# Gathers without an index limit, and edge loads on two queues, in a two-layer graph network kernel

## Chip, cores and metric

One core of a Trainium2 chip runs the kernel. The metric is device time in microseconds (us) for one execution; the kernel before has a median of 1371.82 us over three runs (1371.17 to 1372.31).

## What is computed

There are 100,000 nodes with 32 features (`x`) and 25,000 directed edges (`src`, `dst`), sorted by `dst`. Two layers follow each other, each with a residual and a layer norm over the features:

```python
msg = concat([x[dst], x[src] - x[dst]])               # layer 0, for each edge
m   = relu(relu(relu(msg @ W1 + b1) @ W2 + b2) @ W3 + b3) @ W4 + b4
x   = layernorm(x + segment_sum(m, dst) / maximum(count(dst), 1))

deg   = segment_sum(edge_weight, dst)                 # layer 1, Chebyshev, three terms
w_hat = -dinv[dst] * edge_weight * dinv[src]          # dinv = rsqrt(deg), or 0 where deg is 0
prop  = lambda v: segment_sum(w_hat[:, None] * v[src], dst)
Tx1   = prop(x);  Tx2 = 2 * prop(Tx1) - x
x     = layernorm(x + relu(x @ W[0] + Tx1 @ W[1] + Tx2 @ W[2] + b))
```

`prop` reads a row of a node only where that node has an incoming edge itself: everywhere else `dinv` is 0.

## The kernel before

**Layout.** The 25,000 edges stand as 128 partitions times T = 196 slots, each partition a run of 196 neighbours in `dst` order. The last partition holds 108 edges; the index arrays are filled with a value PAD beyond the last node first, so that the rest of that partition points nowhere. Work on edges goes in 14 chunks of C = 14 slots. LOOPS = 7 loops take two chunks each, one for each half of a double buffer.

**Three kinds of gather and one scatter, all on GpSimd (POOL).** An indirect DMA takes one index in each partition, thus moves up to 128 rows of 32 floats.
- x stage: for each slot one gather of `x[dst]` and one of `x[src]` into `x_ring` (2 x 196). TensorE, ScalarE (ACT) and VectorE (DVE) run the four matrix products, the segment sums by a scan, and the layer norm (`chunk_A` on each engine), and leave `T1`, the row times `dinv`, for each slot.
- y1 and y2 stages: `T1` is stored to a table in DRAM with one row for each slot (`y1_by_slot`, `y2_by_slot`), and each slot gathers the row of its source (196 each, into `y_ring`). Which slot of the table holds a source's row is found by comparing each source with all of `dst` (`compare`, `count`, done in the x stage); the result is `slot_i`. Where a source has no incoming edge, `slot_i` is made larger than the table.
- scatter stage: the finished rows go to `out` (196 scatters).

All of them carry a limit: a register with the largest index allowed (`top_node`, `top_slot`), and `oob_is_err=False`, so that an index over it moves no row. The rings are set to zero once at the start, since what is not moved leaves the old content. Edges whose source has no row also get the weight zero (`w_eff`).

```python
nc.gpsimd.indirect_dma_start(
    out=ring, out_offset=None, in_=table,
    in_offset=bass.IndirectOffsetOnAxis(ap=idx[:, s, k:k + 1], axis=0),
    bounds_check=top, oob_is_err=False).then_inc(done, 16)
```

Nodes whose edges go over the border of two partitions ("joints") are finished apart: their row is put into the y table by one more indirect DMA (`put_joints`, L477) once the last chunk's sums are carried across partitions.

**Dense work.** All 100,000 rows of the graph also need the part that has no edges. It goes in 13 blocks of 60 rows a partition and a tail, beside the y stages, on DVE, ACT and TensorE, with loads and stores on SP (`both`, `dense_*`).

**Order.** Each engine has its own program, in the order in which it stands, and engines wait on counters.
- SP (L332 to L384): waits for four memsets (`v_pad`), then issues the loads of dst, src (counted by `s_nodes`), then weights of the edges, dst one row up, and the neighbours left and right (`s_edges`), each as one DMA for partitions 0 to 126 and one for the last; then 32 loads of the layers' weights, the first block of x, and the stores of the y1 table.
- POOL (L453 to L506): waits for `s_nodes`, copies the indices of the first two chunks into `di_ring` and `si_ring` (L461, L462), and gathers. Before chunk c it waits until ACT has laid out that chunk's indices (`a_idx`) and has read the ring buffer (`a_xd`, set by `keep_x`, L796). Between the tables it waits for the stores (`s_y1`, `s_y2`) and the joint rows (`v_j1`, `v_j2`), puts the joint rows, waits until they have landed, then copies the first y indices (L497) and gathers.
- DVE starts on the edges when `s_nodes` and `s_edges` are complete (L1022), and needs the layers' weights at L1136.

Of the kernel before, what the change touches and what calls it, by code (L numbers as in the profile page):

```python
# [41 lines left out]
def build(nc, x, src, dst, edge_weight, W1, b1, W2, b2, W3, b3, W4, b4, Wc, bc, out):  # L42
# [23 lines left out]
    with ctx:  # L66
# [9 lines left out]
        src_i = sb("src_i", [P, T], I32)  # L76
        w = sb("w", [P, T])
# [24 lines left out]
        w_eff = sb("w_eff", [P, T])  # L102
# [122 lines left out]
        v_rings = sem("v_rings")  # L225
# [96 lines left out]
        NODE_DMAS, EDGE_DMAS = 4, 6  # L322
# [4 lines left out]
        def _(sp):  # L327
            def edge_rows(a, s0, n, m):
                return a[s0:s0 + n * T].rearrange("(p t) -> p t", t=T)[:, 0:m] if n > 1 else \
                    a[s0:s0 + m].rearrange("(p t) -> p t", p=1)  # L330
# [11 lines left out]
            sp.dma_start(dst_up[1:P, :], edge_rows(dst, 0, FULL, T)).then_inc(s_edges, 16)  # L342
            with nc.allow_non_contiguous_dma(reason="one neighbour for each partition"):
                sp.dma_start(dst_x[1:P, 0:1], edge_rows(dst, 0, FULL, T)[:, T - 1:T]).then_inc(s_edges, 16)  # L344
                sp.dma_start(dst_x[0:FULL - 1, T + 1:T + 2],  # L345
                             edge_rows(dst, T, FULL - 1, T)[:, 0:1]).then_inc(s_edges, 16)
# [1216 lines left out]
```

## Time and profile before

| | |
|---|---|
| median of three runs | 1371.82 us |
| profiled execution, its own time | 1374.21 us |
| its span | 1372.4 us |
| busy: POOL | 1009.6 us, 74% |
| busy: DVE | 809.6 us, 59% |
| busy: TensorE (PE) | 541.0 us, 39% |
| busy: ACT | 308.6 us, 22% |
| HBM, read and written | 36 GB/s over the span |

Busy time is what an engine spent inside its instructions. Waiting, register work and the gaps between instructions are not in it, so an engine with 74% can still be the one that everything waits for. A gap that the profile can give to no other engine is called "issue". For an indirect DMA the busy time on POOL is the time in which POOL makes it ready; the rows move afterwards, and their arrival is told apart, as "to landing".

### The profile page before, as it was taken

How to read it: one execution, taken by the hardware profiler on the slowest of the kernel's cores; microseconds unless marked ns; L12 is line 12 of the kernel's file. 1: busy time of each engine (PE TensorE's matmuls, PEld its weight loads, DVE VectorE, ACT ScalarE, POOL GpSimd, SP SyncE). 2: the span in 40 equal slices, each digit the busy share in tenths (PEclk: the TensorE clock that was granted, in tenths of full speed). 3: DMA queues.
4: the chain of work that ended last, by engine and by line, in shares of the span. 5: the costliest groups of instructions: out<-in, count | busy, mean ns of one | idle time of the engine just before them, and what ended most of it. 6: DMA issues, size and time to landing. Idle time of an engine off the chain costs nothing.

```text
span 1372.4 us, 11941 instructions
## 1 busy us (share of the span) xinstructions
PE 541.0 (39%) x2429; PEld 400.9 (29%) x2429; DVE 809.6 (59%) x2056; ACT 308.6 (22%) x572; POOL 1009.6 (74%) x994
## 2 busy tenths in 40 slices
PE   0276444555455545422231322222221366455410
PEld 0144222333332332321221222222221266455400
DVE  4678556665565557577777774666764465333420
ACT  0133222222222221222222221222221122111100
POOL 4777777777777777277777775777777777777775
PEclk9988777767777777656565555565555555555555
DMA  1100000000000001121221221111110000000000
GB/s 25 48 14 13 19 20 19 20 19 20 19 19 13 19 19 31 37 74 67 74 74 45 74 74 37 61 60 60 60 33 32 4 10 11 11 11 11 11 11 9
DMA packets 43828, 44.16 MB, mean 32 GB/s; under 512 B 26257, under 2 KB 40458, under 8 KB 43786
## 3 DMA queue, kind: packets, MB, share of 16 engines
q1 hardware_dynamic: 12298, 32.89, 6.5%
q0 software_dynamic: 31488, 10.89, 4.8%
q14 instruction: 37, 0.30, 0.1%
q8 instruction: 5, 0.08, 0.0%
HBM read 26.52 MB, written 22.48 MB: 36 GB/s over the span
## 4 chain that ended last, share of the span: by engine, by line
POOL 64%; issue 22%; DMA 4%; DVE 3%; PE 3%; SPq 3%; POOLq 0%; ACT 0%; DVEq 0%; ACTq 0%
POOL x_ring L447 26%; POOL y_ring L447 25%; POOL out_dram L517 13%; DMA brow<-in_L_gnn_b_dram 2%; DMA y_ring<-y_by_slot,si_ring 2%; PE bank L717 1%; SPq L354 1%; PE bank L707 0%; PE bank L588 0%; DVE sc_in L1200 0%; DVE sc_out L1119 0%; SPq L344 0%; SPq L345 0%; DMA y_by_slot<-j_y,j_i 0%; SPq L339 0%
## 5 line engine op out<-in xcount | busy, mean ns | idle before, releaser
L447 POOL DMA_INDIRECT y_ring<-y_by_slot,si_ring x392 | 392.7, 1002 | 123.9 <-issue 123.3
L447 POOL DMA_INDIRECT x_ring<-in_x_dram,si_ring x196 | 210.4, 1073 | 59.7 <-issue 59.4
L447 POOL DMA_INDIRECT x_ring<-in_x_dram,di_ring x196 | 200.9, 1025 | 60.6 <-issue 60.6
L517 POOL DMA_INDIRECT out_dram<-o_ring,di_ring x196 | 200.2, 1022 | 61.1 <-issue 60.5
L1105 DVE TENSOR_SCALAR_CACHE_REDUCE hits<-bank,src 128x196 f32<-128x196 f32 x196 | 82.1, 419 | 167.2 <-PE bank L564 162.8
L671 PE MATMUL bank<-ident,x1d 128*128 128x128 f32 x196 | 43.0, 375 | 271.8 <-DVE x1d L1187 271.8
L671 PEld LDWEIGHTS bank<-ident,x1d 128*128 128x128 f32 x196 | 34.2, 198 | 275.1 <-issue 258.5
L717 PE MATMUL bank<-wf,ZT 128*128 128x32 f32 x392 | 87.9, 392 | 29.7 <-ACT ZT L942 29.7
L717 PEld LDWEIGHTS bank<-wf,ZT 128*128 128x128 f32 x392 | 88.1, 332 | 35.2 <-ACT ZT L942 35.2
L573 PE MATMUL bank<-ident,x_ring 128*128 128x128 f32 x98 | 27.6, 429 | 158.9 <-DMA x_ring<-in_x_dram,si_ring 153.9
L1107 DVE TENSOR_SCALAR_CACHE_REDUCE hits<-bank,src 128x196 f32<-128x196 f32 x196 | 81.9, 418 | 0.2
L687 PEld LDWEIGHTS bank<-wd,x1T 128*128 128x128 f32 x392 | 80.6, 284 | 4.0
L687 PE MATMUL bank<-wd,x1T 128*128 128x128 f32 x392 | 79.2, 367 | 0.0
L564 PE MATMUL bank<-d_delta,leT 128*128 128x196 f16 x392 | 63.9, 299 | 35.4 <-DVE hits L1107 35.4
L573 PEld LDWEIGHTS bank<-ident,x_ring 128*128 128x128 f32 x98 | 17.1, 213 | 172.7 <-DMA x_ring<-in_x_dram,si_ring 123.7
L595 PE MATMUL bank<-h,w3s 128*128 128x512 f32 (+1 forms) x112 | 65.0, 715 | 1.1 <-ACT h L771 0.2
L1094 DVE TENSOR_SCALAR_CACHE_REDUCE le<-d_first,src 128x128 f16<-128x128 f32 x200 | 60.8, 342 | 0.0
L1501 DVE TENSOR_SCALAR di_ring<-scat_i 128x14 int32 (+1 forms) x14 | 2.5, 179 | 97.0 <-SPq L434 96.8
L1198 DVE COPY si_ring<-slot_i 128x14 int32 (+1 forms) x24 | 4.4, 185 | 92.8 <-DMA y_ring<-y_by_slot,si_ring 92.8
L752 ACT COPY leT<-bank 128x256 f16<-128x256 f16 x98 | 36.2, 369 | 100.5 <-PE bank L555 100.1
L1231 DVE SCALAR_TENSOR_TENSOR rd<-bank,x1d 128x512 f32<-128x512 f32 (+2 forms) x53 | 33.5, 651 | 42.1 <-PE bank L687 41.2
L758 ACT COPY xT<-bank 128x512 f32<-128x512 f32 (+1 forms) x28 | 14.9, 533 | 177.5 <-PE bank L573 177.5
(238 smaller groups left out, 1385.2 us busy)
## 6 DMA issues: line engine op xcount, KB each, us to landing
xin<-in_x_dram SPq DMA_DIRECT2D x13, 960.0 KB
out_dram<-od SPq DMA_DIRECT2D x13, 960.0 KB
y_by_slot<-T SPq DMA_DIRECT2D x28, 224.0 KB, 1.9
y_ring<-y_by_slot,si_ring POOLq DMA_INDIRECT x392
x_ring<-in_x_dram,di_ring POOLq DMA_INDIRECT x196, 2.4
x_ring<-in_x_dram,si_ring POOLq DMA_INDIRECT x196, 2.4
out_dram<-o_ring,di_ring POOLq DMA_INDIRECT x196, 2.1
brow<-in_L_gnn_b_dram SPq DMA_DIRECT2D x1, 192.0 KB
```

The source lines that it names most:

```text
L447: nc.gpsimd.indirect_dma_start(out=ring, out_offset=None, in_=table, in_offset=bass.IndirectOffsetOnAxis(ap=idx[:, s, k:k + 1], axis=0), b ...
L517: nc.gpsimd.indirect_dma_start(out=out[:, :], out_offset=bass.IndirectOffsetOnAxis(ap=di_ring[:, s, k:k + 1], axis=0), in_=o_ring[:, s, k, ...
L564: ins = pe.matmul(dq_ps[:, j * T:(j + 1) * T], leT[:, b, j * P:(j + 1) * P], d_delta[:, part, :], start=(part == 0), stop=(part == 1))
L573: ins = pe.transpose(xT_ps[:, q * P:(q + 1) * P], x_ring[:, s, t:t + 2, :].rearrange("p a b -> p (a b)"), ident[:, :])
L595: ins = pe.matmul(h3_ps[:, 0:n], w3s[:, g, :], h2[:, g, 0:n], start=(g == 0), stop=(g == 1))
L671: ins = pe.transpose(x1T_ps[b % 2][:, g * P:g * P + pn], x1d[0:pn, r:r + 4, :].rearrange("p a b -> p (a b)"), ident[0:pn, 0:pn])
L687: ins = pe.matmul(hd_ps[b % 2][0:pn, g * P:(g + 1) * P], x1T[:, b % 2, g * P:g * P + pn], wd[:, :], start=False, stop=(g == n - 1), skip_g ...
L717: ins = pe.matmul(hf_ps[:, t * D:(t + 1) * D], ZT[:, b % 2, g * P:(g + 1) * P], wf[:, :], start=True, stop=True)
L752: nc.scalar.copy(leT[:, b, :], leT16_ps[:, 0:2 * P]).then_inc(a_leT, 1)
L1094: ins = dve.tensor_scalar(le[:, b, j, :], d_first[:, :], src4[:, bass.ds(t, 1)], 0.0, ALU.is_le, ALU.add, accum_out=above[:, bass.ds(t, 1)])
L1105: dve.tensor_scalar(hits[:, 2 * j, :], dq_ps[:, j * T:(j + 1) * T], src4[:, bass.ds(t, 1)], 0.0, ALU.is_le, ALU.add, accum_out=below[:, ba ...
L1107: ins = dve.tensor_scalar(hits[:, 2 * j + 1, :], dq_ps[:, j * T:(j + 1) * T], src4[:, bass.ds(t, 1)], 0.0, ALU.is_equal, ALU.add, accum_ou ...
```

## The change

- The gathers of x and of y are issued without the limit; the scatters, the puts of joint rows and the one gather of joint rows keep it. For x, both index arrays are held down to the last node by DVE first (`dst_row`, `src_row`). For y, each table has 128 rows more, which SP fills with zeros; an edge whose source has no row gets the index of a zero row, one for each partition. The rings are no longer set to zero, and `w_eff` goes.
- The loads of dst, src, edge weights and neighbours are split into partitions 0 to 111, 112 to 126 and 127. dst is issued after the first memset, on SP; src after the second, on ACT, with a counter of its own (`s_srcs`); the others follow on SP.
- POOL copies the first y indices before it waits for the stores and puts the joint rows; for that it waits until the gathers before have landed, as `si_ring` is still read by them.

```diff
-        y1_dram = nc.dram_tensor("y1_by_slot", [P * T, D], F32, kind="Internal").ap()
+        y1_dram = nc.dram_tensor("y1_by_slot", [P * T + P, D], F32, kind="Internal").ap()
...
+        SPREAD = 112
+        NODE_DMAS, EDGE_DMAS = 3, 10
...
         def _(sp):
+            sp.wait_ge(v_pad, 1)
+            sp.dma_start(dst_x[0:SPREAD, 1:T + 1], edge_rows(dst, 0, SPREAD, T)).then_inc(s_nodes, 16)
+            sp.dma_start(dst_x[SPREAD:FULL, 1:T + 1],
+                         edge_rows(dst, SPREAD * T, FULL - SPREAD, T)).then_inc(s_nodes, 16)
+            sp.dma_start(dst_x[FULL:P, 1:REM + 1], edge_rows(dst, FULL * T, 1, REM)).then_inc(s_nodes, 16)
             sp.sem_inc(o_od, OFF)
             sp.sem_inc(o_sc, OFF)
             sp.wait_ge(v_pad, 4)
-            sp.dma_start(dst_x[0:FULL, 1:T + 1], edge_rows(dst, 0, FULL, T)).then_inc(s_nodes, 16)
-            sp.dma_start(dst_x[FULL:P, 1:REM + 1], edge_rows(dst, FULL * T, 1, REM)).then_inc(s_nodes, 16)
-            sp.dma_start(src_i[0:FULL, :], edge_rows(src, 0, FULL, T)).then_inc(s_nodes, 16)
-            sp.dma_start(src_i[FULL:P, 0:REM], edge_rows(src, FULL * T, 1, REM)).then_inc(s_nodes, 16)
-            sp.dma_start(w[0:FULL, :], edge_rows(edge_weight, 0, FULL, T)).then_inc(s_edges, 16)
+            sp.dma_start(w[0:SPREAD, :], edge_rows(edge_weight, 0, SPREAD, T)).then_inc(s_edges, 16)
+            sp.dma_start(w[SPREAD:FULL, :],
+                         edge_rows(edge_weight, SPREAD * T, FULL - SPREAD, T)).then_inc(s_edges, 16)
...
             sp.dma_start(xin[:, :, :], x_d[:, 0:R, :]).then_inc(s_xin, 16)
+            sp.wait_ge(v_zero, 1)
+            sp.dma_start(y1_dram[P * T:P * T + P, :], zeros[:, 0:D]).then_inc(s_zero, 16)
+            sp.dma_start(y2_dram[P * T:P * T + P, :], zeros[:, 0:D]).then_inc(s_zero, 16)
...
-            def rows(s, ring, table, idx, k, top, done):
+            def rows(s, ring, table, idx, k, done):
                 nc.gpsimd.indirect_dma_start(
                     out=ring, out_offset=None, in_=table,
-                    in_offset=bass.IndirectOffsetOnAxis(ap=idx[:, s, k:k + 1], axis=0),
-                    bounds_check=top, oob_is_err=False).then_inc(done, 16)
+                    in_offset=bass.IndirectOffsetOnAxis(ap=idx[:, s, k:k + 1], axis=0)).then_inc(done, 16)
...
             pool.wait_ge(s_nodes, 16 * NODE_DMAS)
-            pool.wait_ge(v_rings, 2)
+            pool.wait_ge(s_srcs, 16 * NODE_DMAS)
...
                 if stage == 0:
                     pool.wait_ge(v_slot, 1)
+                    for s in range(2):
+                        for v in range(2):
+                            pool.wait_ge(s_gx[s][v], LOOPS * (64 * PAIRS[v]))
+                    nc.gpsimd.tensor_copy(si_ring[:, :, :], two(slot_i[:, 0:C2])).then_inc(p_idx, 1)
+                    pool.wait_ge(s_zero, 16 * 2)
                     pool.wait_ge(s_y1, 16 * 2 * LOOPS)
                     pool.wait_ge(v_j1, 1)
                     put_joints(y1_dram, j_y1, s_j1)
                 else:
+                    for s in range(2):
+                        pool.wait_ge(s_gy[s], 16 * C * LOOPS)
+                    nc.gpsimd.tensor_copy(si_ring[:, :, :], two(slot_i[:, 0:C2])).then_inc(p_idx, 1)
                     pool.wait_ge(s_y2, 16 * 2 * LOOPS)
...
-                nc.gpsimd.tensor_copy(si_ring[:, :, :], two(slot_i[:, 0:C2])).then_inc(p_idx, 1)
                 pool.wait_ge(p_idx, 3 + stage)
...
         def _(act):
+            act.wait_ge(v_pad, 2)
+            act.dma_start(src_i[0:SPREAD, :], edge_rows(src, 0, SPREAD, T)).then_inc(s_srcs, 16)
+            act.dma_start(src_i[SPREAD:FULL, :],
+                          edge_rows(src, SPREAD * T, FULL - SPREAD, T)).then_inc(s_srcs, 16)
+            act.dma_start(src_i[FULL:P, 0:REM], edge_rows(src, FULL * T, 1, REM)).then_inc(s_srcs, 16)
...
+            act.wait_ge(v_row, 2)
             act.wait_ge(v_deg, 1)
...
-                nc.scalar.copy(di_ring[:, s, :], dst_x[:, bass.ds(c * C + 1, C)])
-                nc.scalar.copy(si_ring[:, s, :], src_i[:, bass.ds(c * C, C)]).then_inc(a_idx, 1)
+                nc.scalar.copy(di_ring[:, s, :], dst_row[:, bass.ds(c * C, C)])
+                nc.scalar.copy(si_ring[:, s, :], src_row[:, bass.ds(c * C, C)]).then_inc(a_idx, 1)
...
-            dve.memset(x_ring[:, :, :, :], 0.0).then_inc(v_rings, 1)
-            dve.memset(y_ring[:, :, :, :], 0.0).then_inc(v_rings, 1)
...
+            dve.wait_ge(s_srcs, 16 * NODE_DMAS)
+            dve.tensor_scalar(dst_row[:, :], dst_x[:, 1:T + 1], float(N - 1), None, ALU.min).then_inc(v_row, 1)
+            dve.tensor_scalar(src_row[:, :], src_i[:, :], float(N - 1), None, ALU.min).then_inc(v_row, 1)
...
+            dve.tensor_scalar(zero_at[:, :], tmp[:, 0:1], float(P * T), None, ALU.add)
+            dve.tensor_scalar(zero_off[:, :], tmp[:, 0:1], float(P * T + T + 1), None, ALU.add)
...
-            at.done(dve.tensor_tensor(w_eff[:, :], w[:, :], tmp[:, :], ALU.mult))
-            at.link(dve.tensor_scalar(below[:, :], below[:, :], float(BIG - T - 1), None, ALU.add))
-            dve.scalar_tensor_tensor(out=slot_i[:, :], in0=tmp[:, :], scalar=-float(BIG), in1=below[:, :],
-                                     op0=ALU.mult, op1=ALU.add).then_inc(v_slot, 1)
+            at.link(dve.scalar_tensor_tensor(out=below[:, :], in0=below[:, :], scalar=zero_off[:, 0:1], in1=tmp[:, :],
+                                             op0=ALU.subtract, op1=ALU.mult))
+            dve.tensor_scalar(slot_i[:, :], below[:, :], zero_at[:, 0:1], None, ALU.add).then_inc(v_slot, 1)
...
-            at.done(dve.tensor_copy(w_ps, w_eff[:, :]))
+            at.done(dve.tensor_copy(w_ps, w[:, :]))
```

## Rows read from the trace of the kernel before

**Rows 1.** Page, chain that ended last: shares of the span by engine and by line.

```profile
POOL 64%; issue 22%; DMA 4%; DVE 3%; PE 3%; SPq 3%; POOLq 0%; ACT 0%; DVEq 0%; ACTq 0%
POOL x_ring L447 26%; POOL y_ring L447 25%; POOL out_dram L517 13%; DMA brow<-in_L_gnn_b_dram 2%; DMA y_ring<-y_by_slot,si_ring 2%; PE bank L717 1%; SPq L354 1%; PE bank L707 0%; PE bank L588 0%; DVE sc_in L1200 0%; DVE sc_out L1119 0%; SPq L344 0%; SPq L345 0%; DMA y_by_slot<-j_y,j_i 0%; SPq L339 0%
```

**Rows 2.** Groups of POOL: count, busy us, mean ns, idle before, releaser.

```profile
L447 POOL DMA_INDIRECT y_ring<-y_by_slot,si_ring x392 | 392.7, 1002 | 123.9 <-issue 123.3 <-DVE sc_in L1200 0.3 <-DVE si_ring L1198 0.3
L447 POOL DMA_INDIRECT x_ring<-in_x_dram,si_ring x196 | 210.4, 1073 | 59.7 <-issue 59.4 <-ACT X L796 0.3
L447 POOL DMA_INDIRECT x_ring<-in_x_dram,di_ring x196 | 200.9, 1025 | 60.6 <-issue 60.6
L517 POOL DMA_INDIRECT out_dram<-o_ring,di_ring x196 | 200.2, 1022 | 61.1 <-issue 60.5 <-DVE di_ring L1501 0.3 <-DVE o_ring L1187 0.3
```

**Rows 3.** Windows: length, busy us (instructions) of PE, PEld, DVE, ACT, POOL, clock, DMA.

```profile
87.00:160.00 73.00, 44.60 (x210) 26.11 (x208) 56.64 (x259) 24.13 (x53) 56.56 (x55) 0.83 0.09 16
160.00:233.00 73.00, 39.55 (x166) 23.25 (x166) 44.89 (x199) 19.04 (x44) 56.55 (x55) 0.73 0.10 19
...
573.00:831.00 258.00, 70.33 (x343) 62.93 (x343) 182.49 (x161) 63.90 (x82) 195.98 (x196) 0.59 0.19 64
...
843.00:1101.00 258.00, 71.55 (x358) 64.09 (x359) 160.91 (x166) 61.12 (x87) 196.71 (x196) 0.58 0.13 44
```

**Rows 4.** Timeline of the first 17 us: start, us, engine, line; idle before, releaser.

```profile
1.08 0.22 DVE L992 MEMSET src_i<- 128x196 int32 x1
...
1.75 0.35 SPq L336 DMA_DIRECT2D dst_x<-in_dst_dram  x1
...
2.68 1.15 SPq L338 DMA_DIRECT2D src_i<-in_src_dram  x1
...
3.88 4.25 SPq L339 DMA_DIRECT2D src_i<-in_src_dram  x1
...
12.95 0.20 POOL L461 COPY di_ring<-dst_x 128x28 int32<-128x28 int32 x1 [11.35 <-DMA src_i<-in_src_dram]
...
14.46 1.20 POOL L447 DMA_INDIRECT x_ring<-in_x_dram,di_ring  x1 [1.16 <-issue]
```

**Rows 5.** DMA issues: count, KB each, median us to landing.

```profile
y_by_slot<-T SPq DMA_DIRECT2D x28, 224.0 KB, 1.9
```

**Rows 6.** Timeline: first edge and weight work, first ring read, first y read.

```profile
23.53 0.27 DVE L1024 TENSOR_SCALAR dst<-dst_x 128x198 f32<-128x198 int32 x1 [14.12 <-DMA dst_x<-in_dst_dram]
...
62.02 0.29 DVE L1137 TENSOR_TENSOR w1s<-w1s,w1b 128x128 f32<-128x128 f32 x1 [3.04 <-DMA brow<-in_L_gnn_b_dram]
...
80.86 0.57 ACT L796 COPY X<-x_ring 128x448 f32<-128x448 f32 x1
...
593.16 0.94 DVE L1200 TENSOR_TENSOR sc_in<-y_ring,bank 128x448 f32<-128x448 f32 x1
```

**Rows 7.** Timeline, from the last x gather to the first y gather.

```profile
543.83 1.00 POOL L447 DMA_INDIRECT x_ring<-in_x_dram,si_ring  x1 [0.30 <-issue]
546.37 0.90 PE L573 MATMUL bank<-ident,x_ring 128*128 128x128 f32 x3 [7.44 <-DMA x_ring<-in_x_dram,si_ring]
...
569.99 1.02 POOL L477 DMA_INDIRECT y_by_slot<-j_y,j_i  x1 [25.16 <-DVE j_y L1402]
...
572.19 0.20 POOL L497 COPY si_ring<-slot_i 128x28 int32<-128x28 int32 x1 [1.19 <-DMA y_by_slot<-j_y,j_i]
...
573.42 1.07 POOL L447 DMA_INDIRECT y_ring<-y_by_slot,si_ring  x1 [1.03 <-issue]
```

**Rows 8.** Timeline of POOL and DVE, from the last y1 gather to the second put.

```profile
829.28 1.00 POOL L447 DMA_INDIRECT y_ring<-y_by_slot,si_ring  x1 [0.30 <-issue]
831.53 0.91 DVE L1200 TENSOR_TENSOR sc_in<-y_ring,bank 128x448 f32<-128x448 f32 x1 [9.87 <-DMA y_ring<-y_by_slot,si_ring]
...
839.15 0.19 DVE L1430 TENSOR_TENSOR j_y<-j_row,j_sq 128x32 f32<-128x32 f32 x1 [2.31 <-DMA j_row<-y_by_slot,j_i]
...
839.62 1.02 POOL L477 DMA_INDIRECT y_by_slot<-j_y,j_i  x1 [1.77 <-DVE j_y L1430]
```

More of the change, by code:

```diff
@@ L76, in build @@
         src_i = sb("src_i", [P, T], I32)
+        dst_row = sb("dst_row", [P, T], I32)
+        src_row = sb("src_row", [P, T], I32)
+        zero_at = sb("zero_at", [P, 1])
+        zero_off = sb("zero_off", [P, 1])
         w = sb("w", [P, T])
@@ L101, in build @@
         same = sb("same", [P, T])
-        w_eff = sb("w_eff", [P, T])
         tmp = sb("tmp", [P, T])
@@ L224, in build @@
         v_fill = sem("v_fill")
-        v_rings = sem("v_rings")
+        v_row = sem("v_row")
+        s_zero = sem("s_zero")
+        v_zero = sem("v_zero")
         v_scan = sem("v_scan")
@@ L320, in build, with edge_rows @@
         out_tail = out[P * R * NK:N, :].rearrange("(p r) f -> p r f", r=TAILR)
-        NODE_DMAS, EDGE_DMAS = 4, 6
+        def edge_rows(a, s0, n, m):
+            return a[s0:s0 + n * T].rearrange("(p t) -> p t", t=T)[:, 0:m] if n > 1 else \
+                a[s0:s0 + m].rearrange("(p t) -> p t", p=1)
+        SPREAD = 112
+        NODE_DMAS, EDGE_DMAS = 3, 10
         WT_DMAS = 32
@@ L335, in _ @@
             sp.wait_ge(v_pad, 4)
[L336 to L340 removed]
+            sp.dma_start(w[0:SPREAD, :], edge_rows(edge_weight, 0, SPREAD, T)).then_inc(s_edges, 16)
+            sp.dma_start(w[SPREAD:FULL, :],
+                         edge_rows(edge_weight, SPREAD * T, FULL - SPREAD, T)).then_inc(s_edges, 16)
             sp.dma_start(w[FULL:P, 0:REM], edge_rows(edge_weight, FULL * T, 1, REM)).then_inc(s_edges, 16)
[L342 removed]
+            sp.dma_start(dst_up[1:SPREAD + 1, :], edge_rows(dst, 0, SPREAD, T)).then_inc(s_edges, 16)
+            sp.dma_start(dst_up[SPREAD + 1:P, :],
+                         edge_rows(dst, SPREAD * T, FULL - SPREAD, T)).then_inc(s_edges, 16)
             with nc.allow_non_contiguous_dma(reason="one neighbour for each partition"):
[L344 to L346 removed]
+                sp.dma_start(dst_x[1:SPREAD + 1, 0:1],
+                             edge_rows(dst, 0, SPREAD, T)[:, T - 1:T]).then_inc(s_edges, 16)
+                sp.dma_start(dst_x[SPREAD + 1:P, 0:1],
+                             edge_rows(dst, SPREAD * T, FULL - SPREAD, T)[:, T - 1:T]).then_inc(s_edges, 16)
+                sp.dma_start(dst_x[0:SPREAD, T + 1:T + 2],
+                             edge_rows(dst, T, SPREAD, T)[:, 0:1]).then_inc(s_edges, 16)
+                sp.dma_start(dst_x[SPREAD:FULL - 1, T + 1:T + 2],
+                             edge_rows(dst, (SPREAD + 1) * T, FULL - 1 - SPREAD, T)[:, 0:1]).then_inc(s_edges, 16)
                 sp.dma_start(dst_x[FULL - 1:FULL, T + 1:T + 2],
@@ L471, in _ @@
                         done = s_gx[s][k // (2 * PAIRS[0])]
-                        rows(s, x_ring[:, s, k, 0:D], x[:, :], di_ring, k, top_node, done)
-                        rows(s, x_ring[:, s, k, D:2 * D], x[:, :], si_ring, k, top_node, done)
+                        rows(s, x_ring[:, s, k, 0:D], x[:, :], di_ring, k, done)
+                        rows(s, x_ring[:, s, k, D:2 * D], x[:, :], si_ring, k, done)
             def put_joints(table, rows_at_joints, done):
@@ L505, in _ @@
                         for k in range(C):
-                            rows(s, y_ring[:, s, k, :], table[:, :], si_ring, k, top_slot, s_gy[s])
+                            rows(s, y_ring[:, s, k, :], table[:, :], si_ring, k, s_gy[s])
             pool.wait_ge(s_od, 16 * (NK + 1))
@@ L1011, in _ @@
             dve.memset(ones[:, :], 1.0)
-            dve.memset(zeros[:, :], 0.0)
+            dve.memset(zeros[:, :], 0.0).then_inc(v_zero, 1)
             dve.memset(onerow[:, :], 1.0)
```

10 lines of the change are left out of this document (4 added, 6 removed).

## Prediction

> **What bounds the kernel now.** I read the chain of waits first: its two lines say that the end is set by GpSimd (POOL) for 64% of the span and by "issue" for 22%, and the lines named are L447, the row gathers, and L517, the final scatter [rows 1]. Little else is on it. Next the groups of POOL: 196 + 196 gathers of x, 392 gathers of y and 196 scatters, each about 1.00 us busy with about 0.30 us of issue before it (59.4 us over 196) [rows 2]. So POOL takes 1.304 us for each, and 980 of them are 1278 us of a span of 1372.4. Last the windows [rows 3]: in every stage POOL runs back to back (55 gathers in 73 us, 196 in 258 us), while VectorE (DVE), the next busiest, has work for 44.89 of 73 us in the steady x stage, and for 182.49 and 160.91 of 258 us in the two y stages. The kernel is therefore a string of indirect DMAs on one engine, plus the time before the first, the two turns between tables, and the tail. A gain has to shorten the string, one of its links, or a gap in it. The profiled execution took 1374.21 us, 2.4 us over the median 1371.82; the sum below is made against the former and carried over to the latter.
>
> **The start.** POOL copies its first indices when dst and src are in SBUF: at 12.95 us, and its first gather starts at 14.46, 1.51 later [rows 4]. The loads were issued on SP, one behind the other, from 1.75 us, after the last of four memsets; the two for src start at 2.68 and 3.88, and the second holds the queue for 4.25 us [rows 4]. After the change dst needs the first memset only and src the second, which starts at 1.08 and lasts 0.22; SP and ScalarE (ACT) issue three loads each. At 0.35 an issue (L336) and 0.03 from memset to issue as now, ACT's last is out at 1.33 + 3 x 0.35 = 2.4. A plain DMA of 224 KB lands 1.9 us after its issue [rows 5], so src is there at 4.3 to 4.5, POOL copies at 4.6, and with the 1.51 as now the first gather starts at about 6.1: 8.3 us earlier. Bounds: if the split into 112 and 15 partitions made each load no quicker, the 11.2 us that both took from 1.75 to 12.95 would be halved at best by the second queue: 1.3 + 5.6, a first gather at 8.4 to 9.2, a gain of 5.2; if the two queues shared what they wait for, only the earlier memset is gained, 0.4. I take 8.3, as the stalled issue in the row looks like one load that waits for another's descriptors and not like 100 KB in transfer.
>
> The Trainium skill, page "DMA: Bandwidth & Descriptors", section "Why a DMA increments its semaphore by 16 and not by 1", says how many of the 16 DMA engines a transfer uses: the largest number up to 16 that divides the outer dimension, so 127 partitions go to one engine, 112 to sixteen and 15 to fifteen. By that rule the split alone would be enough for the 8.3; without it the 5.2 would be the better guess. The hold of 4.25 us behind a load of 127 partitions goes with it.
>
> What could give the 8.3 us back is the other side of the ring. The 57th gather writes over a buffer that ACT must have read first (keep_x, L796, starting at 80.86 and 0.57 long, so done at 81.43) [rows 6]. POOL would want it at 6.1 + 56 x 1.304 = 79.1. If ACT's work stayed where it is, 2.3 us of stall there, once. But that work moves as well: it hangs on DVE, which starts on the edges at 23.53, and on the last weight load, waited for at 62.02 [rows 6]; both loads stand behind the edge loads on SP, whose issues now have no 4 us holds. I cost the cover at nothing, at 2.3 if it fails. The ring memsets that go, the clamp of both index arrays (two DVE instructions) and ACT's wait for them lie in the same stretch, before anything on the chain.
>
> **The turns between tables.** After the last x gather (543.83) POOL waits 25.16 us for the joint rows, puts them at 569.99, copies indices at 572.19 (0.20), and gathers at 573.42 [rows 7]. The copy goes ahead of that wait, into the 25 us; its own wait, for the last gathers to land, ends inside that gap too. From the put's landing (572.17) to the gather 1.25 us are left to win, less what a POOL DMA takes to start after a wait: 0.28 at the second put (839.15 + 0.19 to 839.62) [rows 8], so at most 0.97; at least the 0.20 of the copy, if loop setup fills the rest. I take 0.6; at the second turn the same: 1.2 together, bounds 0.4 and 1.9. In the second turn the copy lies in the wait for the y2 store, in POOL order after the last gather has landed.
>
> **The limit.** 784 of 980 indirect DMAs lose it; the scatters keep it. No indirect DMA in the trace goes without a limit, so its price is bounded. The gain cannot exceed 0.80 us a gather, as the shortest POOL work on 128 partitions in the rows is a copy of 0.20 [rows 7]. The loss: x gathers through si_ring mean 1073 ns, 71 above y's 1002 [rows 2]; I take +0.07 as that end. Between them, the nearest row is y against x: with 100,000 nodes and 25,000 edges a source has an incoming edge with chance 1 - exp(-0.25) = 22%, so a y gather now drops 100 of its 128 rows by this limit, an x gather none, and one of either takes 1.00 us where nothing disturbs it [rows 7, 8]. Time does not follow what the limit decides; I take 0 for it.
>
> The Trainium skill bears on it twice, with opposite answers. "DMA: Bandwidth & Descriptors", section "Latency and other measured facts", puts about 1 us of emission on any DMA issued from GpSimd: the rows' 1.00 agrees, and an estimate by it is that a gather without limit costs the same, which is the sum as I have it. "SBUF — State Buffer", section "A bandwidth-pool intuition that's wrong (but worth ruling out)", has a GpSimd DMA that takes about 620 ns alone: were that a gather without limit, the estimate is 0.38 us off each, and other engines would bind.
>
> **The rows that are no longer dropped.** A y gather then moves 128 rows as an x gather does. The last x gather starts at 543.83 and is read by PE at 546.37, 2.54 later, the last y1 gather at 831.53, 2.25 after 829.28 [rows 7, 8]: 0.25 us more at the end of y1, on the path. Elsewhere it is hidden: chunk 0 of y1 is read by DVE until 593.16 + 0.94 [rows 6], and POOL reuses that buffer at 573.42 + 28 x 1.304 = 609.9, 15.8 us of cover.
>
> **Other waits and edits.** SP waits for a memset and writes zero rows ahead of the y1 stores: behind it stand only those, and the first of them needs the gathers of two chunks, 56 x 1.304 = 73 us of POOL. The slot arithmetic has one dependent step less, while DVE waits for the last messages. Both nothing.
>
> Sum: 8.3 + 1.2 - 0.25 = 9.3 us. 1374.21 - 9.3 = 1364.9; from the median, **1362.5 us**.
>
> **Rivals.**
> 1. *The limit has a price.* For: all 1.00 us are engine time, and a test made for all 128 rows alike would not show in the comparison of x and y. Against: that comparison, and the steadiness of 1.00. Each 0.1 us is 784 x 0.1 = 78 us: 1284 at 0.1, 1240 at 0.156. The floors: x ran ahead in 87 to 160 us, with 259 DVE instructions where the steady 73 us, one pair of chunks, have 199 [rows 3], thus 73 x 199/259 = 56 us a pair of 56 gathers, 1.00 us each, 0.30 off; y1 has DVE work for 182.49 us, 0.93 a gather, 0.37 off, and I take the same for y2. The far end is then 392 x 0.30 + 392 x 0.37 = 263 us, 1100. By the 620 ns of the Trainium skill's "SBUF — State Buffer" the time would come out near that end.
> 2. *The early start is lost.* ACT or the loads are late, as bounded above: 0.4 + 0.4 - 0.25 at worst, about 1371, not distinguishable from no change.
> 3. *Slower: the zero rows are served badly.* 100 of 128 rows in each y gather now come from 128 rows of 128 bytes, 16 KB behind the table, in place of none. Place: the y stages, at the landing. From 1.304 us / 100 = 13 ns a row the landings fall behind POOL, and once a stage's lag has used up the 15.8 us of cover POOL waits. At 14.1 ns two stages of 196 x (1.41 - 1.304) - 15.8 = 5 us eat the 9.3, from there it is slower; at 15 ns they are 2 x (196 x 0.196 - 15.8) = 45 us, and the time is about 1408. Against: x gathers bring 128 rows and land at the pace of issue; but theirs are spread over the whole of x.
>
> **How the numbers follow.** Forecast (limit free, start gained; 1357 to 1369): 0.42. Rival 1: 0.40, half of it with less than 0.07 us a gather, a quarter beyond 0.156. Rival 2: 0.09. Rival 3: 0.09. A change under 0.2%, 2.7 us, can't be told from none here. Forecast and rival 1 are faster: 0.82; rival 2 same: 0.09; rival 3 slower: 0.09. The range leaves out a quarter of rival 1 below 1240 and rival 3 above 1374: 0.10 + 0.09, so 1240 to 1374.
>
> **What would show it.** The first gather at 6 us, not 14.5, and the last x gather as much earlier; y's first gather 0.3 to 0.9 us after the put lands; the mean of L447 still 1.00 us and L517's still 1.02. Rival 1: L447 shorter than L517, POOL waiting for DVE or ACT in the x stage. Rival 2: a wait for ACT at the 57th gather. Rival 3: long landings and DVE waits in y stages. The forecast is wrong if L447's mean moves by over 0.01 us either way, since 784 gathers make 8 us of it.

## The result, and the profile after

The changed kernel takes 1316.08 us (median of four runs, 1314.81 to 1317.22) against 1371.49 us for the kernel before, measured beside it (1370.97 to 1372.31): a ratio of 0.9596, with an interval of 0.9582 to 0.961. It is 55.4 us faster, where 9.3 us were forecast. The profiled execution took 1316.75 us, its span is 1314.9, against 1374.21 and 1372.4; the profile thus accounts for 57.5 us.

First the chain that ended last in the kernel after, shares of the span by engine and by line (it answers to [rows 1]). L466 is the gather, L542 the scatter.

```profile
POOL 65%; issue 24%; PE 3%; DMA 3%; DVE 3%; ACT 0%; POOLq 0%; DVEq 0%; ACTq 0%
POOL x_ring L466 29%; POOL y_ring L466 24%; POOL out_dram L542 12%; DMA y_ring<-y_by_slot,si_ring 2%; PE bank L742 2%; DVE sc_in L1234 1%; PE bank L732 1%; DMA x_ring<-in_x_dram,si_ring 0%; DVE sc_out L1151 0%; DMA y_by_slot<-j_y,j_i 0%; PE bank L676 0%; DVE corr L1213 0%; DVE corr L1523 0%; DVE st L1218 0%; DVE st L1210 0%
```

The same engine and the same lines set the end. What is gone from the line of engines is "SPq 3%" and the load of `brow`, which were the start. So the string of indirect DMAs still binds, and the links of the string are the next thing to look at: the groups of POOL in the kernel after (count, busy us, mean ns of one, idle time before, releaser), for [rows 2].

```profile
L466 POOL DMA_INDIRECT y_ring<-y_by_slot,si_ring x392 | 370.7, 946 | 127.3 <-issue 125.4 <-DVE sc_in L1234 1.2 <-DVE si_ring L1232 0.3
L542 POOL DMA_INDIRECT out_dram<-o_ring,di_ring x196 | 199.1, 1016 | 61.1 <-issue 60.7 <-DVE di_ring L1534 0.3
L466 POOL DMA_INDIRECT x_ring<-in_x_dram,di_ring x196 | 193.7, 988 | 60.6 <-issue 60.6
L466 POOL DMA_INDIRECT x_ring<-in_x_dram,si_ring x196 | 191.7, 978 | 59.7 <-issue 59.4 <-DMA x_ring<-in_x_dram,si_ring 0.3
```

The idle time is as it was, 0.30 us before each and nearly all "issue": no other engine became the bound. The busy time of the three groups without a limit fell from 392.7, 200.9 and 210.4 to 370.7, 193.7 and 191.7, which is 47.9 us; the scatters, which keep their limit, fell by 1.1. Most of the gain stands in these rows.

A mean mixes the usual gather with a few long ones. The view of one line's instructions gives the shortest, median and longest ns of each group, then the stretch. Before:

```profile
L447 POOL DMA_INDIRECT y_ring<-y_by_slot,si_ring x392: 995/1000/1407, 573.4 to 1099.8; - x196
L447 POOL DMA_INDIRECT x_ring<-in_x_dram,di_ring x196: 996/1000/2909, 14.5 to 542.5; - x196
L447 POOL DMA_INDIRECT x_ring<-in_x_dram,si_ring x196: 996/1000/1840, 16.0 to 543.8; - x196
```

And after:

```profile
L466 POOL DMA_INDIRECT y_ring<-y_by_slot,si_ring x392: 940/944/1304, 538.6 to 1043.9; - x196
L466 POOL DMA_INDIRECT x_ring<-in_x_dram,di_ring x196: 940/944/2350, 5.6 to 506.2; - x196
L466 POOL DMA_INDIRECT x_ring<-in_x_dram,si_ring x196: 940/944/1704, 7.0 to 508.9; - x196
```

Every undisturbed gather is shorter by the same 0.056 us, x and y alike: 784 x 0.056 = 43.9 us. The other 4 us of the 47.9 are fewer or shorter long gathers in the x stage.

The scatters keep their limit and were not changed. Before and after:

```profile
L517 POOL DMA_INDIRECT out_dram<-o_ring,di_ring x196: 983/985/1448, 1101.1 to 1361.1; - x196
L542 POOL DMA_INDIRECT out_dram<-o_ring,di_ring x196: 982/982/1447, 1045.2 to 1304.1; - x196
```

Their median fell by 3 ns as well, so 0.003 us of the 0.056 is a difference between the two profiled executions, and 0.053 belongs to the change: 784 x 0.053 = 41.6 us.

The start of the kernel after (start, us, engine, line; idle before and releaser in brackets), for [rows 4 and 6]:

```profile
1.12 0.41 SPq L340 DMA_DIRECT2D dst_x<-in_dst_dram  x1
...
1.33 0.41 ACTq L763 DMA_DIRECT2D src_i<-in_src_dram  x1
...
2.48 0.24 ACTq L766 DMA_DIRECT2D src_i<-in_src_dram  x1
...
4.04 0.20 POOL L479 COPY di_ring<-dst_x 128x28 int32<-128x28 int32 x1 [2.44 <-DMA src_i<-in_src_dram]
...
5.56 1.14 POOL L466 DMA_INDIRECT x_ring<-in_x_dram,di_ring  x1 [1.17 <-issue]
...
64.15 0.57 ACT L827 COPY X<-x_ring 128x448 f32<-128x448 f32 x1
```

No issue of dst or src is held any more (4.25 us before, now 0.22 to 0.69), and the first gather starts at 5.56 instead of 14.46. The last row is the cover that the prediction asked about: ACT has read the first ring buffer at 64.72, and POOL wants to write it at 5.56 + 56 x 1.244 = 75.2.

The turns in the kernel after, POOL and the first read of DVE, for [rows 7 and 8]:

```profile
535.29 1.01 POOL L495 DMA_INDIRECT y_by_slot<-j_y,j_i  x1 [23.00 <-DVE j_y L1435]
...
538.62 0.98 POOL L466 DMA_INDIRECT y_ring<-y_by_slot,si_ring  x1 [2.31 <-issue]
...
784.31 0.94 POOL L466 DMA_INDIRECT y_ring<-y_by_slot,si_ring  x1 [0.30 <-issue]
...
786.60 0.91 DVE L1234 TENSOR_TENSOR sc_in<-y_ring,bank 128x448 f32<-128x448 f32 x1 [8.68 <-DMA y_ring<-y_by_slot,si_ring]
...
794.82 1.02 POOL L495 DMA_INDIRECT y_by_slot<-j_y,j_i  x1 [1.77 <-DVE j_y L1463]
...
798.04 0.97 POOL L466 DMA_INDIRECT y_ring<-y_by_slot,si_ring  x1 [2.21 <-issue]
```

The copy is gone from between put and gather, and yet the gather follows the put by 3.33 and 3.22 us, where it was 3.43 and 3.48. Last the windows of the x stage and of y1 in the kernel after, with the columns of [rows 3]:

```profile
5.56:510.12 504.56, 274.58 (x1160) 158.35 (x1160) 336.32 (x1473) 131.93 (x298) 385.39 (x392) 0.78 0.13 22
538.62:785.25 246.63, 67.41 (x343) 60.44 (x343) 181.38 (x160) 63.91 (x82) 185.05 (x196) 0.61 0.26 77
```

DVE has as much work as before (181.38 us in y1) in 246.63 us instead of 258, so there is still room beside POOL.

Read off the timelines stage by stage, in us (first gather: when it starts; stage: from the first gather's start to the last one's end; y2 until the first scatter starts):

| | first gather | x stage | to put | put to gather | y1 | to put | put to gather | y2 | scatters | rest |
|---|---|---|---|---|---|---|---|---|---|---|
| before | 14.46 | 530.37 | 25.16 | 3.43 | 256.86 | 9.34 | 3.48 | 257.99 | 262.29 | 9.02 |
| after | 5.56 | 504.55 | 25.18 | 3.33 | 246.63 | 9.57 | 3.22 | 247.12 | 261.16 | 8.58 |
| gain | 8.90 | 25.82 | -0.02 | 0.10 | 10.23 | -0.23 | 0.26 | 10.87 | 1.13 | 0.44 |

The gains add up to the 57.5 us of the span. The three gather stages hold 46.9 of them.

### The profile page after: what moved, and what is told of

It reads as the page before. It is cut to its first block, busy times and chain, and to the rows that moved or that the text cites. A ratio compares the mean times of both kernels' runs of the same rounds, so it can differ in the third digit from the quotient of the medians.

```text
span 1314.9 us, 11956 instructions
## 1 busy us (share of the span) xinstructions
PE 541.9 (41%) x2429; PEld 398.4 (30%) x2429; DVE 804.5 (61%) x2057; ACT 308.3 (23%) x572; POOL 960.7 (73%) x994
## 4 chain that ended last, share of the span: by engine, by line
POOL 65%; issue 24%; PE 3%; DMA 3%; DVE 3%; ACT 0%; POOLq 0%; DVEq 0%; ACTq 0%
POOL x_ring L466 29%; POOL y_ring L466 24%; POOL out_dram L542 12%; DMA y_ring<-y_by_slot,si_ring 2%; PE bank L742 2%; DVE sc_in L1234 1%; PE bank L732 1%; DMA x_ring<-in_x_dram,si_ring 0%; DVE sc_out L1151 0%; DMA y_by_slot<-j_y,j_i 0%; PE bank L676 0%; DVE corr L1213 0%; DVE corr L1523 0%; DVE st L1218 0%; DVE st L1210 0%
## 5 line engine op out<-in xcount | busy, mean ns | idle before, releaser
L466 POOL DMA_INDIRECT y_ring<-y_by_slot,si_ring x392 | 370.7, 946 | 127.3 <-issue 125.4
L542 POOL DMA_INDIRECT out_dram<-o_ring,di_ring x196 | 199.1, 1016 | 61.1 <-issue 60.7
L466 POOL DMA_INDIRECT x_ring<-in_x_dram,di_ring x196 | 193.7, 988 | 60.6 <-issue 60.6
L466 POOL DMA_INDIRECT x_ring<-in_x_dram,si_ring x196 | 191.7, 978 | 59.7 <-issue 59.4
L580 PE MATMUL bank<-ident,le 128*128 128x128 f16 x196 | 34.0, 266 | 49.5 <-DVE le L1126 41.3
L589 PEld LDWEIGHTS bank<-d_delta,leT 128*128 128x128 f16 x392 | 40.5, 118 | 39.4 <-issue 38.4
```

Source lines behind the costliest of these rows:

```text
L466: nc.gpsimd.indirect_dma_start(out=ring, out_offset=None, in_=table, in_offset=bass.IndirectOffsetOnAxis(ap=idx[:, s, k:k + 1], axis=0)).t ...
L542: nc.gpsimd.indirect_dma_start(out=out[:, :], out_offset=bass.IndirectOffsetOnAxis(ap=di_ring[:, s, k:k + 1], axis=0), in_=o_ring[:, s, k, ...
L589: ins = pe.matmul(dq_ps[:, j * T:(j + 1) * T], leT[:, b, j * P:(j + 1) * P], d_delta[:, part, :], start=(part == 0), stop=(part == 1))
```

## The experiments

The theory after the result: the test against the limit itself costs 0.053 to 0.056 us of POOL's time in each gather, whatever it decides. Its rivals: the rows that are no longer dropped made the y gathers faster; something else in the change did, as the earlier start or the rings that are no longer set to zero. A second group of questions concerns the zero rows, and a third the start and the turns.

**The limit put back** (e1_limit_back). The changed kernel, with a limit on the x and y gathers that no index exceeds, the zero rows included:

```diff
-            def rows(s, ring, table, idx, k, done):
+            def rows(s, ring, table, idx, k, top, done):
...
-                    in_offset=bass.IndirectOffsetOnAxis(ap=idx[:, s, k:k + 1], axis=0)).then_inc(done, 16)
+                    in_offset=bass.IndirectOffsetOnAxis(ap=idx[:, s, k:k + 1], axis=0),
+                    bounds_check=top, oob_is_err=False).then_inc(done, 16)
```

> The kernel after, with the limit given back to all 784 gathers of x and y; indices are still all in range (sources without a row read the zero rows), start and turns stay as in the kernel after. Theory 1, the limit itself is what costs: each gather goes from 0.944 back to 1.000 us, 784 x 0.056 = 44 us, so 1316 + 44 = 1360, with L470 or so at a median of 1.00 and the first gather still near 5.6 us. Theory 2, the gathers are shorter because no index lies over the limit any more and no row is dropped: the median stays 0.944 and the time 1316.

Measured: 1366.28 us, 0.9937 of the kernel before on that chip (0.992 to 0.9954; 1374.56 there). Against 0.9596 that is 0.0341 x 1371.5 = 47 us given back. Groups of POOL in this kernel:

```profile
L467 POOL DMA_INDIRECT y_ring<-y_by_slot,si_ring x392 | 391.3, 998 | 126.3 <-issue 123.2 <-DVE sc_in L1236 2.1 <-DVE si_ring L1234 0.6
L467 POOL DMA_INDIRECT x_ring<-in_x_dram,si_ring x196 | 211.9, 1081 | 59.7 <-issue 59.7
L467 POOL DMA_INDIRECT x_ring<-in_x_dram,di_ring x196 | 201.3, 1027 | 60.6 <-issue 60.6
```

The means are those of [rows 2] again (998 against 1002, 1081 against 1073, 1027 against 1025), with no row dropped and with all else as in the changed kernel. So it is the limit, not the dropped rows, and not another part of the change. The median gather is 997 ns here against 944 in the kernel after, while the scatters have 982 in both: 53 ns, or 41.6 us of the 47. The long x gathers come back too: what all x gathers together take over their median is 22.4 us here, 19.3 before, 15.3 in the kernel after. The other six kernels of the network without the limit have 13.5 to 16.5. So these few us hang on the limit as well; by which way was not tried.

**The price by itself** (e7_prices). POOL alone, nine series of 48 indirect DMAs in a single run; nothing of the network is computed.

```diff
+            for k in range(M):
+                g.indirect_dma_start(out=ring["free128"][:, k, :], out_offset=None, in_=x[:, :], in_offset=at(near, k)).then_inc(done["free128"], 16)
+            pool.wait_ge(done["free128"], 16 * M)
...
```

> Nothing of the network is computed: POOL alone issues nine series of 48 indirect DMAs, with all other engines idle: gathers of x with a limit (128 partitions), without, with a limit that drops all 128 rows, with and without on 64 and on 16 partitions, and scatters with and without. If the price of the limit is a fixed one for each DMA, with minus without is 0.056 us at 128, 64 and 16 partitions; if it is paid for each row, it is 0.056, 0.028 and 0.007. If what is dropped matters, the series that drops all differs from 1.00 us. A scatter without a limit is 0.056 below 0.98 if the price is the limit's and not the gather's.

Measured, by line (shortest/median/longest ns, stretch). L46, L49 and L52 have 128 partitions: with a limit, without, and with a limit that drops every row. L61 and L64 have 16 partitions, with and without; L67 and L70 are scatters, with and without.

```profile
L46 POOL DMA_INDIRECT lim<-in_x_dram,near x48: 996/1000/1188, 1.9 to 63.3; - x48
L49 POOL DMA_INDIRECT free<-in_x_dram,near x48: 943/947/962, 66.0 to 124.8; - x48
L52 POOL DMA_INDIRECT none<-in_x_dram,beyond x48: 996/1000/1005, 127.4 to 188.6; - x48
...
L61 POOL DMA_INDIRECT lim<-in_x_dram,near x48: 878/882/912, 311.5 to 367.3; - x48
L64 POOL DMA_INDIRECT free<-in_x_dram,near x48: 835/840/850, 369.8 to 423.6; - x48
L67 POOL DMA_INDIRECT t_lim<-lim,put_a x48: 983/985/1046, 425.9 to 486.6; - x48
L70 POOL DMA_INDIRECT t_free<-lim,put_a x48: 968/972/976, 489.0 to 549.0; - x48
```

The limit costs 53 ns at 128 partitions, 39 at 64 (941 against 902) and 42 at 16: neither all fixed nor by the row. L46 against L49 is the comparison that the prediction lacked, the same gather with and without a limit. L52 repeats the one that it had: with every row dropped the time is 1000, the same as with none dropped. What the test decides costs nothing; that it is made costs 53. At a scatter it costs only 13 ns, so taking it from the 196 scatters would bring an estimated 196 x 0.013 = 2.5 us, and what it drops there would need rows to go to. Why the scatter pays less stays open.

**One zero row for all** (e5_one_zero_row). In the changed kernel each partition has a zero row of its own; here all share one. That is the slower rival, made as hard as it can be.

```diff
-            dve.tensor_scalar(zero_at[:, :], tmp[:, 0:1], float(P * T), None, ALU.add)
-            dve.tensor_scalar(zero_off[:, :], tmp[:, 0:1], float(P * T + T + 1), None, ALU.add)
+            dve.tensor_scalar(zero_at[:, :], tmp[:, 0:1], 0.0, float(P * T), ALU.mult, ALU.add)
+            dve.tensor_scalar(zero_off[:, :], tmp[:, 0:1], 0.0, float(P * T + T + 1), ALU.mult, ALU.add)
```

> The kernel after, but every source without a row reads one and the same zero row, in place of 128 rows, one for each partition. My third rival said that reads crowded on few rows land late and stop POOL from 13 ns a row. If crowding costs at all, it shows here, 128 times stronger: landings of y gathers over the 2.4 us median, waits of DVE for them, and a time over 1316; at 20 ns a row, 2.0 us a gather, the y stages take some 250 us more. If it does not, the median landing stays at 2.4 us and the time at 1316.

Measured in a single run: 1424.13 us, 1.036 of the kernel before on that chip (1374.56). Against 0.9596 that is some 105 us more than the kernel after. The rows of this kernel: the y gathers' DMA issues (count, median us to landing), the y1 window, and the waits of DVE for these landings (us, count, longest).

```profile
y_ring<-y_by_slot,si_ring POOLq DMA_INDIRECT x392, 13.7
```

```profile
538.40:822.00 283.60, 67.98 (x343) 60.78 (x343) 174.66 (x154) 59.74 (x78) 184.66 (x196) 0.58 0.84 62
```

```profile
DVE si_ring L1232 <- DMA y_ring<-y_by_slot,si_ring: 173.6, 24, 14.8
```

A gather costs POOL what it did (184.66 / 196 = 0.94 us), but the rows take 13.7 us to arrive instead of 2.4, the DMA engines are busy for 0.84 of the stage instead of 0.26, and DVE and with it POOL wait (197.4 us idle before the y gathers instead of 127.3). So the mechanism of rival 3 exists. With 128 zero rows it does not appear: 2.4 us to landing.

**How few rows are too few** (e9_few_rows). POOL alone, five series of 48 gathers that name 1, 4, 16, 128 neighbouring and 128 distant rows, in a single run; nothing of the network is computed.

```diff
+            for n, every in (("one", 0), ("near", 1), ("wide", 700)):
+                dve.tensor_scalar(at_rows[n][:, :], part[:, :], float(every), None, ALU.mult).then_inc(v_id, 1)
+            for n, share in (("four", 32), ("sixteen", 8)):
+                dve.tensor_scalar(at_rows[n][:, :], part[:, :], 1.0 / share, 0.5 / share - 0.5, ALU.mult, ALU.add).then_inc(v_id, 1)
...
```

> Nothing of the network is computed: POOL alone issues five series of 48 gathers without a limit, 128 indices each, that name one row of x, four neighbouring rows (32 reads of each), sixteen (8 of each), 128 neighbouring rows, and 128 rows 700 apart. In the run with one zero row 100 of 128 reads were of one row and a gather took about 1.55 us in place of 1.25, about 15 ns a read. If the reads of one row are what stands in line, the series of one row lasts 128 x 15 = 1.9 us a gather, that of four rows falls under POOL's 1.25, and sixteen, 128 neighbours and 128 far rows all run at 1.25. If it is closeness in memory, the four rows and the sixteen (512 and 2048 bytes) are slow as well, and the 128 neighbours (16 KB) perhaps.

Measured, DMA issues (count, median us to landing) and POOL's timeline:

```profile
one<-in_x_dram,at_one POOLq DMA_INDIRECT x48, 14.4
four<-in_x_dram,at_four POOLq DMA_INDIRECT x48, 2.6
sixteen<-in_x_dram,at_sixteen POOLq DMA_INDIRECT x48, 2.3
near<-in_x_dram,at_near POOLq DMA_INDIRECT x48, 2.3
wide<-in_x_dram,at_wide POOLq DMA_INDIRECT x48, 2.3
```

```profile
1.88 1.09 POOL L40 DMA_INDIRECT one<-in_x_dram,at_one  x1 [0.88 <-DVE at_sixteen L62]
...
84.18 0.94 POOL L43 DMA_INDIRECT four<-in_x_dram,at_four  x1 [22.55 <-DMA one<-in_x_dram,at_one]
```

48 gathers of one row take from 1.88 to 84.18, 1.71 us each or 13.4 ns a read, and POOL waits 22.55 us for them at the end. With four rows the landings keep pace, and 128 neighbouring rows land like distant ones. Reads of the very same row stand in line; that the rows lie close together does not matter here. Two rows, or few rows inside the whole kernel, were not tried.

**The start, taken apart** (e2_one_queue, e3_no_split). The first keeps the split into 112, 15 and 1 partitions and issues src on SP behind dst; the second keeps the two queues and loads dst and src as 127 + 1.

```diff
-            act.wait_ge(v_pad, 2)
-            act.dma_start(src_i[0:SPREAD, :], edge_rows(src, 0, SPREAD, T)).then_inc(s_srcs, 16)
+            sp.wait_ge(v_pad, 2)
+            sp.dma_start(src_i[0:SPREAD, :], edge_rows(src, 0, SPREAD, T)).then_inc(s_srcs, 16)
...
```

> The kernel after, with the three loads of src issued on SP behind those of dst, and none on ACT; the split into 112, 15 and 1 partitions stays. If the split alone makes the start early, src is issued some 1.1 us later, after dst's three issues (2.32 us), done issuing at 3.7, and the first gather starts at 6.8 in place of 5.56: 1317.3. If the second queue is what makes it early, the loads stand one behind the other as in the kernel before, the first gather comes at 9 us or later, and the time is 1320 or more.

```diff
-            act.dma_start(src_i[0:SPREAD, :], edge_rows(src, 0, SPREAD, T)).then_inc(s_srcs, 16)
-            act.dma_start(src_i[SPREAD:FULL, :],
-                          edge_rows(src, SPREAD * T, FULL - SPREAD, T)).then_inc(s_srcs, 16)
+            act.dma_start(src_i[0:FULL, :], edge_rows(src, 0, FULL, T)).then_inc(s_srcs, 16)
...
```

> The kernel after, with dst and src each loaded by one DMA for partitions 0 to 126 and one for the last, as in the kernel before, but still dst on SP and src on ACT; the other edge loads stay split. If the split is what counts, both loads take 5 to 6 us each (11.2 us for the two in the kernel before) and if they stand in line for the same DMA engine all of 11 us: a first gather between 9 and 13 us, 1320 to 1324. If the queue is what counts, the first gather stays at 5.6 and the time at 1316.

Measured: 1318.2 us, ratio 0.9598 (0.9582 to 0.9614), with one queue; 1326.93 us, 0.9664 (0.9649 to 0.9679), without the split. POOL's first instructions with one queue:

```profile
4.64 0.20 POOL L484 COPY di_ring<-dst_x 128x28 int32<-128x28 int32 x1 [3.04 <-DMA src_i<-in_src_dram]
...
6.16 1.14 POOL L471 DMA_INDIRECT x_ring<-in_x_dram,di_ring  x1 [1.17 <-issue]
```

And without the split:

```profile
13.17 0.32 POOL L477 COPY di_ring<-dst_x 128x28 int32<-128x28 int32 x1 [11.56 <-DMA src_i<-in_src_dram]
...
14.84 1.14 POOL L464 DMA_INDIRECT x_ring<-in_x_dram,di_ring  x1 [1.17 <-issue]
```

Two queues without the split start the first gather at 14.84, no earlier than before (14.46). The split without the second queue starts it at 6.16, 8.30 us earlier than before. The split is nearly the whole gain of the start; the second queue adds 0.60 us to it (5.56), and nothing without it.

**The turns, taken apart** (e4_copy_late, e6_peeled, e8_waits_early). The first puts the copy of the y indices back behind the puts:

```diff
-                    nc.gpsimd.tensor_copy(si_ring[:, :, :], two(slot_i[:, 0:C2])).then_inc(p_idx, 1)
...
                     put_joints(y2_dram, j_y2, s_j2)
+                nc.gpsimd.tensor_copy(si_ring[:, :, :], two(slot_i[:, 0:C2])).then_inc(p_idx, 1)
                 pool.wait_ge(p_idx, 3 + stage)
```

> The kernel after, with the copy of the first y indices put back behind the put of the joint rows, at both turns. Theory A, the 1.2 us between the landing of the put and the first y gather are POOL's entry into the loop, and the copy with its wait runs beside it: the time stays at 1316 within 0.5 us, and the turn from put to first gather is 3.4 us as in both kernels. Theory B (the term of my sum): the copy is worth 0.6 us at each turn, here hidden by something else that got longer: 1317.2.

Measured: 1321.26 us, ratio 0.9614 (0.9598 to 0.963), whose interval overlaps that of the kernel after. In its timeline:

```profile
534.42 1.02 POOL L495 DMA_INDIRECT y_by_slot<-j_y,j_i  x1 [24.37 <-DVE j_y L1434]
...
536.71 0.20 POOL L521 COPY si_ring<-slot_i 128x28 int32<-128x28 int32 x1 [1.27 <-DMA y_by_slot<-j_y,j_i]
...
537.94 1.01 POOL L466 DMA_INDIRECT y_ring<-y_by_slot,si_ring  x1 [1.03 <-issue]
```

Put to gather is 3.52 and 3.49 us in the two turns, so the moved copy is worth 0.19 and 0.27. Something else fills the time between landing and gather, and it is POOL's own. Three theories: entering the loop, the three waits and the counter step in front of the gathers, or a gather that itself starts so late after a wait for a DMA. The second kernel writes the first pass of the gather loops out ahead of the loop:

```diff
-                with pool.Fori(0, LOOPS) as i:
-                    for s in range(2):
+                for s in range(2):
+                    y_pair(0, s)
+                with pool.Fori(1, LOOPS) as i:
+                    for s in range(2):
+                        y_pair(i, s)
...
```

> The kernel after, with the first pass of each of the three gather loops on POOL written out ahead of the loop. Theory A, the 1.17 us from the last wait to the first gather is entry into the loop: at the start (copy to first gather 1.52 us) and at both turns (put to first gather 3.33) it falls by 0.9 us each, 2.6 us in all: 1313.5, and none of it returns, since POOL is busy with gathers when it enters the loop later. Theory B, it is what any indirect DMA after a wait takes in this place: no change, 1316.

Measured: 1317.25 us, 0.96 (0.9586 to 0.9613). The turn in its timeline:

```profile
534.06 1.01 POOL L499 DMA_INDIRECT y_by_slot<-j_y,j_i  x1 [22.99 <-DVE j_y L1443]
...
537.18 0.98 POOL L466 DMA_INDIRECT y_ring<-y_by_slot,si_ring  x1 [2.12 <-DMA y_by_slot<-j_y,j_i]
```

3.12 instead of 3.33 us (2.99 instead of 3.22 in the second turn), and 1.35 instead of 1.52 from POOL's first copy to the first gather: entering the loop is 0.2 us, and the theory that it fills the gap falls. The third takes the second kernel and moves those waits and the step ahead of the puts:

```diff
+                    pool.wait_ge(p_idx, 3)
+                    need(pool, v_idx, -1)
+                    need(pool, v_y, -1)
+                    pool.sem_inc(p_begun)
                     put_joints(y1_dram, j_y1, s_j1)
...
-                pool.wait_ge(p_idx, 3 + stage)
```

> The run with written-out first passes, and in it also the three waits and the counter step that stand between the put of the joint rows and the first y gather moved ahead of the put, at both turns; after the put only its own wait is left. In that run the put's start to the first gather took 3.12 and 2.99 us, 2.2 of it until the put lands, so 0.8 to 0.9 remain. Theory A, POOL's sequencer spends them on those four instructions: the put to the first gather falls to 2.5 us, the 0.28 after a wait that the second put shows; 1.2 us in all, 1315 to 1316. Theory B, the gather itself needs that long after the wait for a DMA: 3.0 us as before. The time alone can't tell them apart, the timeline can.

Measured: 1316.91 us, 0.9589 (0.9576 to 0.9603). Its timeline:

```profile
538.20 1.02 POOL L499 DMA_INDIRECT y_by_slot<-j_y,j_i  x1 [23.87 <-DVE j_y L1451]
...
540.62 0.98 POOL L466 DMA_INDIRECT y_ring<-y_by_slot,si_ring  x1 [1.40 <-DMA y_by_slot<-j_y,j_i]
```

2.42 us from put to gather, 2.41 in the second turn: the four small instructions took 0.70 and 0.58 us. That is what stood between landing and gather, and the third theory, by which it would have stayed at 3.0, falls too. Neither kernel is measurably faster than the one after: together 1.7 us (3.33 + 3.22 to 2.42 + 2.41) are gone from the turns, and the five runs of the last lie between 1313.5 and 1321.08. Its profiled execution is the slowest of the five, with 506.93 us of x stage against 504.55.

## Why the prediction was right or wrong

**The limit: the step that failed.** The prediction took 0 for it, between -0.07 and +0.80 us a gather. It is 0.053 (e1 and e7), for 784 gathers 41.6 us, over four times the whole forecast of 9.3. The bounds held it; the choice between them did not. The argument was that a y gather drops 100 of 128 rows by the limit, an x gather none, and both take 1.00 us. The comparison is sound, and e7 repeats it cleanly (1000 with none dropped, 1000 with all), but it answers another question: what the outcome of the test costs. Both sides of it make the test, so its own price is in both and cancels. No row of the trace before bears on that price, and "nearest row" then picked a row that couldn't tell. The prediction even named the hole under its first rival ("a test made for all 128 rows alike would not show in the comparison") and went past it. With 8 us on each 0.01 us, the honest state was that the size of this term was unknown.

**The first rival was right**, and by its own arithmetic: 1362.5 less 41.6 is 1320.9, against 1316.08 measured. Of the rest some 4 us lie in the x stage, where the long gathers shrank with the limit. Its floors were not reached: POOL never waits for DVE or ACT for more than 1.2 us in a group of gathers, and at 1.24 us a gather it is still above them (1.00 in x, 0.93 in y).

The page "SBUF — State Buffer" of the Trainium skill, section "A bandwidth-pool intuition that's wrong (but worth ruling out)", has a DMA of GpSimd that takes about 620 ns alone. No run here shows an indirect one so short: without a limit it is 0.944 us at 128 rows, and 0.840 at 16. The page "DMA: Bandwidth & Descriptors" of the Trainium skill, section "Latency and other measured facts", with about 1 us, is the closer to these rows.

**The start: right in its size and in the split, not in its reason.** 8.3 us were forecast, 8.90 came: the loads landed 0.5 us earlier than worked out. With the loads unsplit e3 has 14.84, so the load of 127 partitions is what was slow, and the second queue, on which the lower guess of 5.2 stood, gains nothing by itself; not even the 0.4 for the earlier memset is left there. But the prediction chose 8.3 because an issue was held for 4.25 us, as if a load waited for another's descriptors. In e3 the four issues of dst and src take 0.36 to 0.52 us, none is held, and the loads land as late as before. The hold is not what made them late. The rule of the Trainium skill, "DMA: Bandwidth & Descriptors", section "Why a DMA increments its semaphore by 16 and not by 1", by which 127 partitions go to one DMA engine and 112 to sixteen, agrees with both runs (14.84 without the split, 6.16 with it on one queue). The cover at the ring held, with about 10 us to spare (64.72 against 75.2), so rival 2's late ACT did not come.

**The turns: mis-sized.** 1.2 us forecast, 0.36 measured (0.10 and 0.26), just under the lower bound of 0.4; against e4, which differs by the copy alone, it is 0.46. The copy was taken as the smaller part of what stood between landing and gather. It is all that the change removed; 0.6 to 0.7 us of waits and a counter step and 0.2 us of loop entry stayed.

**The rows that are no longer dropped: the number met by luck.** 0.25 us were forecast at the end of y1 (the two rows it was read from, 2.54 and 2.25, differ by 0.29), and from the last gather's end to the second put it is 0.23 longer. But the place named was the landing: from the last gather's start to DVE's read it is 2.29 instead of 2.25, so 0.04. Of the rest, 0.06 is only the shorter gather, whose end comes earlier, and 0.13 stands between that read and the put (8.22 against 8.09), where no row of a y gather is waited for. That the landings are hidden elsewhere held: y gathers land in 2.4 us, and no gather is held up by them.

**Rival 3** did not happen, but not for want of a mechanism. Its threshold was 13 ns a row, and reads of one and the same row cost 13.4 ns each; on one zero row the kernel took 1424 us. On 128 rows it isn't there.

**Open:** why the limit costs 13 ns at a scatter and 53 at a gather, why the long x gathers are shorter without it, and what makes them long at all. One coincidence for whoever looks further: in the kernel after, all 13 x gathers that overlap the addition on DVE at L1319 (0.63 us each) are over 0.03 us longer than the median, as 45 of all 392 are; before it was 12 of 13 (L1285). No run tested it.

## What to carry to other kernels

Where a string of indirect DMAs on GpSimd sets the time, an index limit is paid in every one of them, here 53 of 1000 ns in a gather and 13 of 985 in a scatter, whether or not it drops anything; indices held in range beforehand and a few spare rows for the misses do without it, but the misses must be spread over several rows (128 were used here, four were enough with POOL alone), as one row for all costs more than the limit did. When two operations take the same time on different data, this says what the data costs, and nothing about a step that both of them make: such a step needs a run without it, or a range and a forecast that leave its size open. A load over partitions is better cut into 112 and 15 than given 127 at once, before a second queue is thought of.

## What was not expected of the hardware

An indirect DMA hardly gets cheaper with fewer rows: 0.947 us at 128 partitions, 0.902 at 64, 0.840 at 16. By an estimate from the first and the last, about 0.82 us are fixed and a row costs about 1 ns, with 0.30 us to the next gather on top. Reads of a single row stand in line at 13.4 ns each, and with POOL alone four rows are already enough to hide this. And on POOL three waits that are long satisfied and a counter step take 0.6 to 0.7 us, three times what a copy of 128 x 28 takes.
